# Attention output projection: summing the two halves of a head's output before W_O, two heads at a time

### What is the reference?

```python
h = _layernorm(x) * (1 + ca) + sa
k, q, v = W_K h, W_Q h, W_V h            # einsums, per head
scores = einsum('biph,biqh->biqp', k, q)  # causal mask, then
attn = softmax(masked / sqrt(64))
z = einsum('biph,biqp->biqh', v, attn)
z_flat = transpose(z, (0, 2, 1, 3)).reshape(B, S, 16 * 64)
x = x + ga * einsum('df,bqf->bqd', W_O, z_flat)
h = _layernorm(x) * (1 + cb) + sb
x = x + gb * experts(h)                   # router, top 2 of 8, W1, relu, W2
```

### Which lines change?

ScalarE still copies each head's 128 rows out of PSUM. Transfers then bring the halves of two heads together: `z_first` ends up with the first half of the even head in rows 0 to 63 and the second half of the odd head in rows 64 to 127, and `z_moved` holds the two other halves. GpSimd adds the two, rounds the sum of 128 rows, and subtracts, once for a pair of heads, in steps (0, 0) and (1, 0) of the following turn. The projection takes three products per pair (hi hi, hi lo, lo hi), six per turn. W_O is kept once per pair, not stacked, so its store is one transfer and its load is half as large. GpSimd's splits of the expert weights move to the steps with u = 1. For the last pair ScalarE writes the parts of the last head straight from PSUM, and VectorE adds and subtracts.

```diff
             def project(i, bank):
                 pe.wait_ge(wo_staged, i * 16 + 16)
-                for h in range(HEADS):
-                    nc.tensor.matmul(bank, wo_in[:, h, 0, :], z_hi[:, h, :], start=(h == 0), stop=False)
-                    last = nc.tensor.matmul(bank, wo_in[:, h, 1, :], z_mix[:, h, :], start=False, stop=(h == HEADS - 1))
+                for g in range(HEADS // 2):
+                    last = product(nc, bank, wo_in[:, g, 0, :], wo_in[:, g, 1, :], z_hi[:, g, :], z_lo[:, g, :],
+                                   start=(g == 0), stop=(g == HEADS // 2 - 1))
                 last.then_inc(projected, 1)
...
                         if (s, u) == (1, 0) and not first:
                             pe.wait_ge(k_lo_done, (i * 2 + 2) if last else (i * 2 + 3))
-                            pe.wait_ge(z_lo_done, i * HEADS)
-                            pe.wait_ge(z_mixed, i * 32)
+                            pe.wait_ge(z_lo_done, i * 2)
                             project(i - 1, proj(0))
...
-            def mix(i, h, n=2):
-
-                sp.wait_ge(z_hi_done, i * HEADS + (h + n))
-                sp.dma_start(f32(z_mix[rows_of(1), h:h + n, :]), f32(z_hi[rows_of(0), h:h + n, :])).then_inc(z_mixed, 16)
+            def carry_z(i, h):
+                g = h // 2
+                wait_apart(sp, z_copied, i * HEADS + (h + 1))
+                if h % 2 == 0:
+                    sp.dma_start(z_moved[g][rows_of(0), :], z_first[g][rows_of(1), :]).then_inc(z_carried[0], 16)
+                else:
+                    wait_apart(sp, z_carried[0], i * 32 + (g + 1) * 16)
+                    sp.dma_start(z_moved[g][rows_of(1), :], z_second[rows_of(0), :]).then_inc(z_carried[1], 16)
+                    sp.dma_start(z_first[g][rows_of(1), :], z_second[rows_of(1), :]).then_inc(z_carried[1], 16)
...
                     fill(i)
-                    mix(i - 1, 0)
+                    carry_z(i - 1, 2)
                 double_keys(i * 2 + 1, 1)
                 if not last:
                     load_qk(i * 2 + 3, 1)
                 if not first:
-                    mix(i - 1, 2)
+                    carry_z(i - 1, 3)
                 if not last:
                     double_keys(i * 2 + 2, 0)
                     load_qk(i * 2 + 4, 0)
+                carry_z(i, 0)
                 if not first:
                     load_wo(i)
+                carry_z(i, 1)
...
-            def split_z(i, h):
-                wait_apart(pool, z_copied, i * HEADS + (h + 1))
-                if h == 0:
-
-                    wait(pool, projected, i)
-                    pool.nop(nofuse=True)
-                nc.gpsimd.tensor_copy(z_hi[:, h, :], z_rows[h % 2][:]).then_inc(z_hi_done, 1)
-                wait_apart(pool, z_hi_done, i * HEADS + (h + 1))
-                nc.gpsimd.tensor_tensor(z_mix[rows_of(0), h, :], z_rows[h % 2][rows_of(0), :], f32(z_hi[rows_of(0), h, :]),
-                                        ALU.subtract).then_inc(z_lo_done, 1)
+            def split_z(i, g):
+                wait_apart(pool, z_carried[1], i * 64 + (g + 1) * 32)
+                nc.gpsimd.tensor_tensor(z_sum[:], z_first[g][:], z_moved[g][:], ALU.add).then_inc(z_summed, 1)
+                wait_apart(pool, z_summed, i * 2 + (g + 1))
+                nc.gpsimd.tensor_copy(z_hi[:, g, :], z_sum[:]).then_inc(z_hi_done, 1)
+                wait_apart(pool, z_hi_done, i * 2 + (g + 1))
+                nc.gpsimd.tensor_tensor(z_lo[:, g, :], z_sum[:], f32(z_hi[:, g, :]), ALU.subtract).then_inc(z_lo_done, 1)
...
                         if not (first and s == u == 0):
                             normalise(1 - u, n - 1, 1)
-
-                        if (s, u) == (1, 1):
-                            split_z(i, 0)
+                        if s == u == 0 and not first:
+
+                            split_z(i - 1, 0)
+                        if (s, u) == (1, 0) and not first:
+                            split_z(i - 1, 1)
                         normalise(u, n, 0)
-                        if s == 0 and not first:
-                            split_z(i - 1, 2 + u)
-                        if (s, u) == (1, 1):
-                            split_z(i, 1)
-                        if s != u:
+                        if u == 1:
                             split_piece(i, s)
...
-            def copy_z(m, u):
+            def copy_z(i, h):
+                m, g = i * HEADS + h, h // 2
                 act.wait_ge(attended, m + 1)
-                wait(act, z_lo_done, m - 1)
-                nc.scalar.activation(z_rows[u][:], ps_z[:], ACT.Copy).then_inc(z_copied, 1)
+
+                if h % 2:
+                    wait(act, z_carried[1], i * 64 + g * 32)
+                nc.scalar.activation((z_second if h % 2 else z_first[g])[:], ps_z[:], ACT.Copy).then_inc(z_copied, 1)
...
             act.wait_ge(attended, 4 * TURNS)
-            nc.scalar.activation(z_hi[:, HEADS - 1, :], ps_z[:], ACT.Copy).then_inc(last_z_hi, 1)
-            act.wait_ge(last_z_hi, 1)
-            nc.scalar.activation(z_mix[rows_of(1), HEADS - 1, :], f32(z_hi[rows_of(0), HEADS - 1, :]), ACT.Copy).then_inc(last_z_mix, 1)
+            act.wait_ge(z_carried[0], TURNS * 32)
+            nc.scalar.activation(z_first[1][rows_of(1), :], ps_z[rows_of(1), :], ACT.Copy)
+            nc.scalar.activation(z_moved[1][rows_of(1), :], ps_z[rows_of(0), :], ACT.Copy).then_inc(z_copied, 1)
+            act.wait_ge(z_summed, 2 * TURNS)
+            nc.scalar.activation(z_hi[:, 1, :], z_sum[:], ACT.Copy).then_inc(z_hi_done, 1)
```

More of the change, by code:

```diff
@@ L104, in build @@
                 qk_split=nc.dram_tensor("qk_split", (PAIRS, P, 4 * P), F32, kind="Internal").ap(),
-                wo_split=nc.dram_tensor("wo_split", (H, P, 2 * D), F32, kind="Internal").ap(),
+                wo_split=nc.dram_tensor("wo_split", (PAIRS, P, 2 * D), F32, kind="Internal").ap(),
                 gate_rows=nc.dram_tensor("gate_rows", (B, D), F32, kind="Internal").ap(),
@@ L232, in prepare @@
         wo = sb("wo_sb", [D, H * DH])
-        qk_split, wo_split = sb("qk_made", [P, PAIRS, 4, P], F32R), sb("wo_made", [P, PAIRS, 3, D], F32R)
+        qk_split, wo_split = sb("qk_made", [P, PAIRS, 4, P], F32R), sb("wo_made", [P, PAIRS, 2, D], F32R)
         rw1_raw = sb("rw1_raw", [P, F])
@@ L257, in kept @@
                 return qk_split[:, 4 * g:4 * g + 4, 2 * lo + kind, :]
-            return wv_split[:, 2 * g:2 * g + 2, lo, :] if kind == 2 else wo_split[:, 4 * g:4 * g + 4, 2 * lo, :]
+            return wv_split[:, 2 * g:2 * g + 2, lo, :] if kind == 2 else wo_split[:, 4 * g:4 * g + 4, lo, :]
         def made(n):
@@ L284, in _ @@
             sp.dma_start(dram["qk_split"].rearrange("g p c -> p g c"), f32(qk_split[:].rearrange("p g v n -> p g (v n)"))).then_inc(split_stored, 16)
[L285 to L290, removed]
+            sp.dma_start(dram["wo_split"].rearrange("g p c -> p g c"), f32(wo_split[:].rearrange("p g v n -> p g (v n)"))).then_inc(split_stored, 16)
             sp.wait_ge(gates_ready, 1)
@@ L294, in _ @@
             sp.wait_ge(staged, 2 * 16)
-            sp.wait_ge(split_stored, 5 * 16)
+            sp.wait_ge(split_stored, 2 * 16)
             sp.wait_ge(gates_stored, 16)
@@ L335, in _ @@
                 act.wait_ge(weights_done, n + 1)
-                if n >= 6:
-                    nc.scalar.activation(wo_split[:, 4 * (n - 6):4 * (n - 6) + 4, 1, :], made(n), ACT.Copy)
                 nc.scalar.activation(kept(n, 0), made(n), ACT.Copy).then_inc(weights_hi, 1)
@@ L518, in attention @@
         pt_hi, pt_lo = (sb(f"pt_{v}", [P, PT_COLS], F32R) for v in ("hi", "lo"))
-        z_rows = [sb(f"z_rows{u}", [P, S]) for u in range(2)]
-        z_hi, z_mix = (sb(n, [P, HEADS, S], F32R) for n in ("z_hi", "z_mix"))
-        wo_in = sb("wo_in", [P, HEADS, 2, D], F32R)
+        z_first, z_second = [sb(f"z_first{g}", [P, S]) for g in range(2)], sb("z_second", [P, S])
+        z_moved = [sb(f"z_moved{g}", [P, S]) for g in range(2)]
+        z_sum = sb("z_sum", [P, S])
+        z_hi, z_lo = (sb(n, [P, HEADS // 2, S], F32R) for n in ("z_hi", "z_lo"))
+        wo_in = sb("wo_in", [P, HEADS // 2, 2, D], F32R)
         ps_s = [pb(f"ps_scores{i}", 512) for i in range(2)]
@@ L538, in attention @@
         turned, pt_hi_done, pt_lo_done = sem("turned"), sem("pt_hi_done"), sem("pt_lo_done")
-        attended, z_copied, z_hi_done, z_lo_done, z_mixed = (sem(n) for n in ("attended", "z_copied", "z_hi_done", "z_lo_done", "z_mixed"))
-        last_z_hi, last_z_mix = sem("last_z_hi"), sem("last_z_mix")
+        z_carried = [sem(f"z_carried{u}") for u in range(2)]
+        attended, z_copied, z_summed, z_hi_done, z_lo_done = (
+            sem(n) for n in ("attended", "z_copied", "z_summed", "z_hi_done", "z_lo_done"))
         projected, summed = sem("projected"), sem("summed")
@@ L589, in load_wo @@
                 wait_apart(sp, projected, i)
-                sp.dma_start(f32(wo_in[:].rearrange("p h v n -> p h (v n)")),
```

(30 more changed lines are left out.)

### Where does the old version spend its time?

One profiled execution on the slowest core, in us unless ns is written; L12 is line 12 of the kernel. 1 busy time (PEld: TensorE's weight loads), 2 busy tenths in 40 slices (PEclk: granted clock), 3 DMA queues, 4 the chain that ended last, 5 costly groups with the idle time before them and its releaser, 6 DMA issues. The chain is left out here.

```text
span 1050.1 us, 26709 instructions
## 1 busy us (share of the span) xinstructions
PE 939.7 (89%) x6072; PEld 847.2 (81%) x6072; DVE 849.6 (81%) x2518; ACT 845.1 (80%) x2104; POOL 730.1 (70%) x1056
## 2 busy tenths in 40 slices
PE   3379999999999999999999999999889949998980
PEld 3268888888889888898888988898677848888980
DVE  5568999999999999899999999999747636766775
ACT  2569999999999999999999999999755518977860
POOL 4227877787777877788777877778624674778880
PEclk9589999999999999999999999999987858999995
DMA  7666677776677676767777767776360129898736
GB/s 187 200 178 186 184 189 187 200 219 167 186 213 207 181 195 187 196 177 217 187 188 222 196 167 205 195 204 182 86 200 24 62 83 289 250 296 238 232 99 240
DMA packets 146881, 196.93 MB, mean 188 GB/s; under 512 B 21467, under 2 KB 95086, under 8 KB 146832
## 3 DMA queue, kind: packets, MB, share of 16 engines
q1 hardware_dynamic: 139024, 185.80, 63.3%
q0 software_dynamic: 4544, 8.47, 2.3%
q10 hardware_dynamic: 3264, 2.10, 0.7%
HBM read 79.55 MB, written 43.33 MB: 117 GB/s over the span
## 5 line engine op out<-in xcount | busy, mean ns | idle before, releaser
L685 POOL TENSOR_SCALAR probs<-probs,inv_sum 128x512 f32<-128x512 f32 (+3 forms) x512 | 265.4, 530 | 166.1 <-DVE inv_sum L839 165.9
L784 ACT ACTIVATE probs<-probs,neg_max 128x512 f32<-128x512 f32 (+3 forms) x512 | 284.4, 563 | 33.4 <-DVE neg_max L854 32.4
L854 DVE CUSTOM_DVE_ANT_0 probs<-ps_scores,mask 128x512 f32<-128x512 f32 (+3 forms) x512 | 236.3, 481 | 22.6 <-PE ps_scores L940 21.3
L835 DVE TENSOR_TENSOR pt_lo<-ps_probsT,pt_hi 128x384 fp32r<-128x384 f32 (+1 forms) x256 | 209.9, 824 | 32.8 <-ACT pt_hi L755 32.4
L696 POOL TENSOR_TENSOR z_mix<-z_rows,z_hi 64x512 fp32r<-64x512 f32 x127 | 163.8, 1290 | 19.1 <-POOL z_hi L694 2.0
L755 ACT ACTIVATE pt_hi<-ps_probsT 128x384 fp32r<-128x384 f32 (+1 forms) x256 | 166.6, 704 | 6.1 <-PE ps_probsT L962 0.9
L939 PE MATMUL ps_scores<-k_twice,q_both 128*128 128x256 f32 (+2 forms) x512 | 164.6, 332 | 6.7 <-DMA k_pad<-k_lo 1.8
L962 PE MATMUL ps_probsT<-ident,probs 128*128 128x128 f32 x1280 | 161.2, 273 | 0.0
L940 PE MATMUL ps_scores<-k_pad,q_both 128*128 128x256 f32 (+2 forms) x512 | 161.1, 325 | 0.0
L954 PE MATMUL ps_z<-pt_lo,values 128*128 128x256 f32 (+2 forms) x512 | 160.6, 324 | 0.0
L953 PE MATMUL ps_z<-pt_hi,values 128*128 128x256 f32 (+2 forms) x512 | 156.7, 327 | 3.7 <-DVE pt_lo L835 3.7
(11 more groups left out here) (220 smaller groups left out, 2206.4 us busy)
## 6 DMA issues: line engine op xcount, KB each, us to landing
k_twice<-k_hi SPq DMA_DIRECT2D x256, 128.0 KB, 2.8
hT<-split_weights SPq DMA_DIRECT2D x39, 512.0 KB
slots<-empty_records SPq DMA_DIRECT2D x32, 520.0 KB, 4.2
k_pad<-k_lo SPq DMA_DIRECT2D x128, 128.0 KB, 2.5
wo_in<-wo_split SPq DMA_DIRECT2D x32, 512.0 KB, 4.2
w_in<-qk_split SPq DMA_DIRECT2D x63, 256.0 KB, 2.6
z_mix<-z_hi SPq DMA_DIRECT2D x63, 256.0 KB, 2.9
split_weights<-weight_split SPq DMA_DIRECT2D x32, 256.0 KB, 3.8
```

The lines of the kernel that those rows point to most:

```text
L685: nc.gpsimd.tensor_scalar(probs[u][:, at], probs[u][:, at], inv_sum[:, u, k:k + 1], 1.0, ALU.mult, ALU.mult).then_inc(normed, 1)
L784: nc.scalar.activation(probs[u][:, s_cols(qt)], probs[u][:, s_cols(qt)], ACT.Exp, bias=neg_max[:, u, k:k + 1], scale=-1.0, accum_out=row_s ...
L835: nc.vector.tensor_tensor(pt_lo[:, a:b], ps_pt[:, a:b], f32(pt_hi[:, a:b]), ALU.subtract).then_inc(pt_lo_done, 1)
L854: nc.vector.tensor_tensor_reduce(probs[u][:, s_cols(qt)], ps_s[k % 2][:, 0:WIDTH[qt]], mask[:, S - WIDTH[qt]:S], -SM_SCALE, HUGE, ALU.add, ...
```

### How long did it take before?

| | us |
|---|---|
| median of 3 runs (1052.14 to 1056.2) | 1054.16 |
| profiled execution, own time | 1052.09 |
| its span in the trace | 1050.1 |
| busy in the span: TensorE, VectorE, ScalarE, GpSimd | 939.7, 849.6, 845.1, 730.1 |
| busy in the 300 us from 100 to 400: TensorE | 297.80 |
| the same: VectorE | 274.60 |
| the same: ScalarE | 283.34 |
| the same: GpSimd | 232.35 |

### What was expected?

TensorE, nearly full (297.8 of 300 us), was taken to set the turn: stalled 2.2 us, less 0.5 saved and 0.3 slack, about 1.4 us, 43 us over 31 turns, plus 1 to 2: about 1099; predicted 1098 us, range 1068 to 1118.

### What happened to the run time?

Run time went up by 8.3%.

The changed kernel takes 1144.13 us (median of 4 runs) against 1054.76 us before, a ratio of 1.083 (95% interval 1.0797 to 1.0862): slower by about 89 us. The ratio leaves out the slowest of the four runs, 1153.15 us, which had the lowest granted clock; the three others took 1135.98 to 1147.07 us. The changed kernel's profiled execution took 1141.19 us with a span of 1138.9 us.

A forecast was written before the change was run, and what follows sets the result against it.

The forecast's parts named there:

- Saving two of eight matmuls a turn, 15 us: Projection in the attention loop: six matmuls instead of eight save at most 0.48 us a turn, about 15 us over 32 turns.
- GpSimd's chain ends after TensorE is ready: Third head step: GpSimd's add, cast and subtract of the second pair end at 401.3, the projection started at about 399.1.
- The wait, 2.2 us a turn less some 0.3 us of slack: Before the projection: TensorE stalls about 2.2 us a turn, gets 0.5 back; other steps' slack leaves about 1.4, 43 us over 31 turns.
- The serial add in the last head, 1 to 2 us: Last head, end of the attention loop: the add now stands in series and adds 1 to 2 us.

### Why was the prediction wrong?

It had the direction and the cause, and too small a size: 1098 us with a range up to 1118, measured 1144.13. The steps that failed are the size of the wait, put at 1.9 us a turn net of slack where it cost about 2.8, and TensorE's clock, which was put at nothing and cost about 19 us: some 48 us too little in all. The main cause of the outcome is that TensorE now waits once a turn, in front of the projection, for GpSimd to add, round and subtract the second pair. With that wait gone and all the rest of the change kept (TensorE projecting data that had long been there) the kernel took 1030.88 us, 113 us less than the change and 24 us less than the kernel before.

- **Saving two of eight matmuls a turn, 15 us: right.** With two products of each turn left out of the kernel before, and nothing else changed, it took 1039.58 us; the loop was 14.3 us shorter. The full TensorE in the profile was the real bound.
- **GpSimd's chain ends after TensorE is ready: right.** In a turn of the kernel after, TensorE ends the transposes at 414.94 and GpSimd the subtract at 417.48. With the add left out of the second pair's chain, the wait fell from 2.9 to 1.4 us a turn and the kernel took 1075.62 us.
- **The wait, 2.2 us a turn less some 0.3 us of slack: too small.** It measured 2.9 us. Without its effect on the clock it costs about 88 us in the loop, 2.8 us in each of 31 turns, where the prediction had 59 us. The chain was summed from durations alone and was taken to begin 2.65 us after the step's first scores; it began 3.05 us after them (414.05 against 411.00), with 0.26 us of that spent on the landing of the transfers. From there to the first matmul it took 3.67 us, not 3.5, since 0.24 us pass between the subtract's end and the matmul's start. That is 0.6 us for the turn read; the rest is slack that did not come back, as a turn lost about as much as the wait lasted.
- **The clock: left out.** The prediction had all matmuls at one speed. After one wait of 2.8 us the clock was 0.50 for 3.2 us, with matmuls 0.42 us apart instead of 0.24, and 12 of 30 turns show such a stretch. With 11 useless matmuls in front of the wait the clock stayed at 1.00, the loop was 24.1 us shorter and the kernel took 1113.92 us. Of the 24.1 us, 2.0 arose ahead of the first wait, where the loop's first 5.1 us ran at a clock of 0.50 in the change and 0.95 in that run, and some 3 come from a start 0.1 us sooner behind each wait, so about 19 us, an estimate, are the clock's. The Trainium skill, "TensorE: Matmul & The Clock Gate", section "HAM oscillation — how this bites in real kernels", describes a like case with waits of some 3 to 5 us for transfers: the array idles between bursts, is throttled, and starts the next burst slowly. This trace agrees in kind, with a clock of 0.50 right after a wait; its waits last 2.7 to 3.0 us, and most of them passed without a slow stretch.
- **The preparation: left out, on the other side.** The loop's first scores come at 55.9 us instead of 61.5. Before, W_O's stacked parts were stored by four transfers, whose issues alone took 7.44 us of the queue; now it is one, issued in 1.11 us, and the loop can't start before the stores have landed. The transfer queue's last wait ahead of the loop is for the gates' rows, which are issued right behind W_O's: at 40.62 us before and at 34.67 after. W_O's parts were not ready any sooner: the queue's wait for them ended at 30.60 us before and at 30.98 after. That is read from the two traces; no run changed the store alone. Three more runs kept the new store and changed other parts, and all had their first scores within 0.1 us of 55.9; the run with two products left out of the old kernel had them at 62.0.
- **The serial add in the last head, 1 to 2 us: right by the timelines.** From ScalarE's first operation on the last head's output to the first matmul of its projection it is 1.67 us before and 3.36 after, 1.7 us more; the rows stand below. The 2.4 us by which all that follows the loop is longer don't show it: with the same end the three runs that kept it took 299.7 to 303.1 us there, and the old end took 301.3 and, with two products left out, 303.1.

The stores of W_O and of the gates' rows, from the timelines of the transfer queue in the preparation, before:

```profile
33.14 7.44 SPq L289 DMA_DIRECT2D wo_split<-wo_made  x4
40.62 2.40 SPq L292 DMA_DIRECT2D gate_rows<-gates  x1
```

and after:

```profile
33.52 1.11 SPq L285 DMA_DIRECT2D wo_split<-wo_made  x1
34.67 3.82 SPq L287 DMA_DIRECT2D gate_rows<-gates  x1
```

The last head's way to its projection, before:

```profile
760.81 0.60 ACT L796 ACTIVATE z_hi<-ps_z 128x512 fp32r<-128x512 f32 x1 [3.08 <-PE ps_z L954]
...
762.48 0.77 PE L927 MATMUL ps_scores<-z_hi,wo_in 128*128 128x512 f32 x1 [0.86 <-DVE z_mix L889]
```

and after:

```profile
847.26 0.59 ACT L802 ACTIVATE z_first<-ps_z 64x512 f32<-64x512 f32 x1 [2.30 <-PE ps_z L964]
...
850.62 0.49 PE L91 MATMUL ps_scores<-z_hi,wo_in 128*128 128x512 f32 x1 [2.74 <-DVE z_lo L900]
```

The sum as measured, for the loop: 14.9 us saved (672.4 us without the wait against 687.3 before) and 106.9 us lost to the wait, which makes the 92.0 us; about 88 of the 106.9 are the wait itself and about 19 the clock, by the estimate above. With 5.6 us gained ahead of the loop and 2.4 us lost behind it, the cause of which is open beyond the 1.7 us of the last head, that is 88.8 us.

### What carries over to other kernels?

When work is gathered into larger pieces, look at when the last piece is ready and not at how much work is left: here GpSimd had less to do and TensorE fewer matmuls, and the kernel lost 8%, because work that used to be spread over the turn now stood in a chain of three operations that ended just behind the place where its result is used. Sum such a chain from the event that really frees it, with a landing and a semaphore's delay between engines, and set it against the consumer's time of arrival in the same step. And price an idle TensorE higher than its idle time: here a wait of 2.9 us cost about another 0.6 us a turn through the clock.

### What did the runs show of the hardware?

Useless matmuls made the kernel faster: 11 of them in front of a wait, written to a bank that is overwritten, took about 22 us from the 30 turns that have them, over leaving TensorE idle there. Of 30 waits of 2.7 to 3.0 us in one execution only 12 were followed by a stretch at the lower clock, six at once and six about 1.5 us into the work, always in pairs of successive turns; so two turns with the same wait differed by more than 1 us.

The same add of 128 rows by 512 columns stands on both engines in the kernel after, in the loop on GpSimd and at its end on VectorE (timelines):

```profile
414.05 1.27 POOL L694 TENSOR_TENSOR z_sum<-z_first,z_moved 128x512 f32<-128x512 f32 x1 [0.26 <-DMA z_first<-z_second]
```

```profile
848.49 0.69 DVE L898 TENSOR_TENSOR z_sum<-z_first,z_moved 128x512 f32<-128x512 f32 x1 [1.38 <-ACT z_moved L803]
```

It takes 1.27 and 0.69 us, a factor of 1.8. The Trainium skill, "GPSIMD Engine Reference", section "Performance versus the Vector engine", has GpSimd about twice as slow for an add of two inputs; the trace agrees. A chain that a full engine waits for is a poor place for that factor.
